# A transformer layer with 32 routed experts: the third batch routed earlier, the first block table built earlier, a shared product moved behind the last heads

### What does this kernel compute?

```python
x = _layernorm(x + _L0_attn_ref(x, ...), axis=-1)      # 16 heads, RoPE on q and k, softmax(q k^T / 8) v, w_out
flat = x.reshape(B * T, D)                             # 2048 tokens, 128 wide
logits = flat.astype(jnp.float32) @ router_w.T + router_bias
scores = jax.nn.softmax(logits, axis=-1)               # over 32 experts
topk_scores, topk_idx = jax.lax.top_k(scores, TOPK)    # 4 of them
topk_scores = topk_scores / jnp.clip(topk_scores.sum(axis=-1, keepdims=True), 1e-12, None)
h = jax.nn.silu(jnp.einsum('nd,ehd->neh', flat, gate_w)) * jnp.einsum('nd,ehd->neh', flat, up_w)
expert_out = jnp.einsum('neh,edh->ned', h, down_w)
out = (sel * topk_scores[:, :, None]).sum(axis=1)      # sel: the 4 chosen rows of expert_out
out = out + jax.nn.silu(flat @ sgate_w.T) * (flat @ sup_w.T) @ sdown_w.T
x = _layernorm(x + out, axis=-1)
```

### Which lines change?

The ranks of batch 2 (the third) are made in step 1 of slot 30 instead of step 3, its place, slots and gates in steps 2 and 3 of slot 30 instead of steps 0 to 2 of slot 31. The first table's steps go forward by two to four steps, and the result is kept in the second slot behind the last instead of among the shared items. The shared expert's first gate product stands behind the last projection instead of in front of it. For the last batch the division of the gates stands behind the slots. The product that spreads the first table goes to bank 2.

```diff
+        def place_step(b):
+            return (rank_slot(b), 2) if b == LAST_B - 1 else (rank_slot(b) + 1, 0)
-        FULL_SUM, FULL_SPREAD = 1, 5
+        FULL_SUM, FULL_SPREAD = 1, 2
...
-                    if s == rank_slot(n) + 1:
+                    if s == place_step(n)[0]:
                         pe.wait_ge(r_placed, n + 1)
...
-                if p == SLOTS - 2:
+                if p == SLOTS - 3:
                     pe.wait_ge(t_counted, 1)
...
-                if k == SHARED:
-                    pe.wait_ge(t_ready, 1)
...
                 if at == 0:
                     pe.wait_ge(r_placed, LAST_B)
-                    pe.wait_ge(y_added, 2 * (SLOTS - 3) + 1)
+                    pe.wait_ge(y_added, 2 * (SLOTS - 4) + 1)
...
-                    if s == LAST - 1 and j == 1:
-                        shared_gate(0)
...
-                            if s == rank_slot(b):
+                            if s == rank_slot(b) and b < LAST_B - 1:
                                 pe.wait_ge(y_added, 2 * (s - 2) + 1)
                                 route_ranks(b, MISC_1)
-                        if s == SLOTS - 1:
-                            table_turn(0)
-                    if s == SLOTS and j == 1:
+                    if (s, j) == (rank_slot(LAST_B - 1), 1):
+                        pe.wait_ge(y_added, 2 * (s - 3) + 1)
+                        route_ranks(LAST_B - 1, MISC_1)
+                    if (s, j) == (SLOTS - 1, 1):
+                        table_turn(0)
+                    if (s, j) == (SLOTS, 0):
                         table_sum(0)
-
+                    if (s, j) == (SLOTS, 3):
+                        full_spread()
+
+            shared_gate(0)
+            pe.wait_ge(t_ready, 1)
             shared_up(0)
-            full_spread()
...
-                    if j == 0 and s == SLOTS:
+                    if (s, j) == (SLOTS - 1, 2):
                         count_full()
...
-                        if j == 0 and s == rank_slot(b):
+                        early = b == LAST_B - 1
+                        if (s, j) == ((rank_slot(b) - 1, 3) if early else (rank_slot(b), 0)):
                             route_mark()
-                        if j == 1 and s == rank_slot(b):
+                        if (s, j) == (rank_slot(b), 0 if early else 1):
                             route_pick(b)
-                        if j == 2 and s == rank_slot(b):
+                        if early and (s, j) == (rank_slot(b), 1):
+                            route_total()
                             route_weights()
-                        if j == 0 and s == rank_slot(b) + 1:
+                        if (s, j) == (rank_slot(b), 2) and b < LAST_B - 1:
+                            route_total()
+                            route_weights()
+                        if (s, j) == place_step(b):
                             route_clear(b)
-                        if j == 1 and s == rank_slot(b) + 1:
+                        if (s, j) == ((rank_slot(b), 3) if early else (rank_slot(b) + 1, 1)):
                             route_slots(b)
-                        if j == 2 and s == rank_slot(b) + 1:
+                        if (s, j) == ((rank_slot(b), 3) if early else (rank_slot(b) + 1, 2)):
                             route_gates(b)
-                    if j == 1 and s == SLOTS + 1:
+                    if (s, j) == (SLOTS, 1):
                         find_full()
+                    if (s, j) == (SLOTS, 2):
+                        spread_full()
+                    if (s, j) == (SLOTS + 1, 1):
+                        keep_full()
...
                 if k == 2:
-                    keep_full()
...
                     route_pick(LAST_B)
-                    route_weights()
+                    route_total()
                 if k == 3:
                     route_place(LAST_B)
                     route_clear(LAST_B)
                     route_slots(LAST_B)
+                    route_weights()
```

More of the change, by code:

```diff
@@ L1313, in route_pick, with route_total @@
                 chain(nc.vector.tensor_tensor(weights_tok[:], picked[:], soft, ALU.mult))
+            def route_total():
+                chain(nc.vector.tensor_reduce(total, weights_tok[:], AX_X, ALU.add))
             def route_weights():
-                chain(nc.vector.tensor_reduce(total, weights_tok[:], AX_X, ALU.add))
                 chain(nc.vector.tensor_scalar(total, total, 1e-12, None, ALU.max))
@@ L1398, in find_full, with spread_full @@
                                               below[:, 0, 0:1, :].broadcast_to([P, 2, EXPERTS]), ALU.mult))
+            def spread_full():
                 chain(nc.vector.tensor_reduce(table[:, 0:2, 0], table_parts[:, 0:2, 0, :], AX_X, ALU.add))
```

### What did one profiled run look like?

How to read it: one execution, slowest core, us unless ns; L and a number is a source line. 1 busy time by engine, 2 the same in 40 slices (tenths; PEclk the granted TensorE clock), 3 DMA queues, 4 the chain that set the end, 5 groups by cost and what they waited for, 6 DMA issues and landing times.

```text
span 706.3 us, 13661 instructions
## 1 busy us (share of the span) xinstructions
PE 643.0 (91%) x4190; PEld 382.7 (54%) x4190; DVE 512.4 (73%) x1307; ACT 404.2 (57%) x989; POOL 465.6 (66%) x443
## 2 busy tenths in 40 slices
PE   4699999999999998999999999999997898877795
PEld 2355555555555554655565555555554575544552
DVE  6757787877787998687798878779878554555425
ACT  2555665666765555567565656656544256656623
POOL 6167676776666565668888789887273776666640
PEclk9889999999999999999999999999999999999999
DMA  6256544566444444541111221111029233333234
GB/s 230 87 154 225 162 150 152 170 211 209 155 150 148 162 142 160 200 160 43 43 44 46 61 54 47 44 43 43 6 94 367 82 92 99 91 98 93 86 148 183
DMA packets 56006, 87.14 MB, mean 123 GB/s; under 512 B 10240, under 2 KB 25856, under 8 KB 54784
## 3 DMA queue, kind: packets, MB, share of 16 engines
q1 hardware_dynamic: 30736, 37.77, 18.8%
q10 hardware_dynamic: 20592, 38.54, 14.9%
q0 software_dynamic: 4608, 9.97, 3.9%
HBM read 21.76 MB, written 48.76 MB: 100 GB/s over the span
## 4 chain that ended last, share of the span: by engine, by line
PE 64%; DVE 13%; SPq 9%; issue 7%; ACT 5%; DMA 1%; ACTq 0%; DVEq 0%
PE psum L478 14%; PE psum L493 14%; PE psum L464 12%; SPq L421 8%; PE psum L596 4%; DVE neg_max L1226 3%; DVE x_tok L1252 3%; PE psum L512 2%; PE psum L516 2%; PE psum L513 2%; ACT arena L972 2%; PE psum L893 1%; DVE probsT L1234 1%; DVE normed_tok L1155 1%; PE psum L764 1%
## 5 line engine op out<-in xcount | busy, mean ns | idle before, releaser
L972 ACT ACTIVATE arena<-psum,neg_max 128x512 f32<-128x512 f32 x256 | 173.7, 684 | 181.8 <-DVE neg_max L1226 181.8
L1226 DVE TENSOR_REDUCE neg_max<-psum 128x1 f32<-128x512 f32 x256 | 164.7, 685 | 88.5 <-PE psum L464 87.5
L478 PE MATMUL psum<-ident,arena 128*128 128x128 f32 x1024 | 140.6, 281 | 2.0 <-ACT probsT L991 1.9
L493 PE MATMUL psum<-probsT,arena 128*64 128x512 f32 x512 | 138.0, 618 | 0.0
L478 PEld LDWEIGHTS psum<-ident,arena 128*128 128x128 f32 x1024 | 110.3, 141 | 49.7 <-issue 39.9
L1819 POOL DMA_INDIRECT choices<-headT,y_idx x80 | 78.7, 984 | 36.2 <-DVE headT L1614 18.9
L1727 POOL TENSOR_TENSOR qk_flat<-qk_flat,rope_sb 128x512 f32<-128x512 f32 x30 | 38.3, 1278 | 83.8 <-DMA qk_swap<-qk_flat 83.8
L1234 DVE COPY probsT<-psum 128x512 f32<-128x512 f32 x128 | 87.2, 681 | 2.6 <-PE psum L478 2.6
L1741 POOL TENSOR_TENSOR qk_lo<-qk_flat,qk_hi 128x512 fp32r<-128x512 f32 x60 | 77.0, 1284 | 4.7
L991 ACT ACTIVATE probsT<-psum 128x512 f32<-128x512 f32 x128 | 76.2, 595 | 5.1 <-PE psum L478 5.1
L1252 DVE SCALAR_TENSOR_TENSOR x_tok<-psum,inv_sum,x_tok 128x128 f32<-128x128 f32 x256 | 71.5, 342 | 2.0 <-PE psum L596 2.0
(11 more groups left out here) (224 smaller groups left out, 1086.4 us busy)
## 6 DMA issues: line engine op xcount, KB each, us to landing
rows<-shared_sb ACTq DMA_DIRECT2D x36, 1024.0 KB, 6.1
qk_swap<-q_sin SPq DMA_DIRECT2D x120, 64.0 KB
qk_swap<-qk_flat SPq DMA_DIRECT2D x120, 64.0 KB
arena<-in_expert_w SPq DMA_DIRECT2D x4, 1536.0 KB, 13.2
probsT<-rows SPq DMA_DIRECT2D x128, 36.0 KB
arena<-choices SPq DMA_DIRECT2D x4, 1024.0 KB, 7.7
choices<-headT,y_idx POOLq DMA_INDIRECT x80
probsT<-rows SPq DMA_DIRECT2D x16, 72.0 KB
```

Of the source, the lines that this page charges most:

```text
L478: mm = nc.tensor.transpose(psum[:, (TURN_A, TURN_B)[a], i * P:(i + 1) * P], probs[:, 2 * (p % 2) + a, i, j * P:(j + 1) * P], ident[:])
L493: mm = nc.tensor.matmul(psum[HALF_ROWS[a], MIX, :], v_sb[:, j, pair // TILES, col:col + HEAD_DIM], probsT[:, n % 2, a, :], start=(j == 0), ...
L972: nc.scalar.activation(probs[:, 2 * (s % 2) + a, j, :], psum[:, u % SCORE_BANKS, :], ACT.Exp, bias=neg_max[:, s % 2, a, j:j + 1], accum_ou ...
L1226: nc.vector.tensor_reduce(neg_max[:, s % 2, a, j:j + 1], psum[:, u % SCORE_BANKS, :], AX_X, ALU.max, negate=True).then_inc(maxed, 1)
```

### How fast was the old version?

| | value |
|---|---|
| median of three runs | 707.77 us (702.5 to 709.18) |
| the profiled execution: its own time, its span | 708.17 us, 706.3 us |
| TensorE busy | 643.0 us (91%) |
| VectorE busy | 512.4 us (73%) |
| GpSimd busy | 465.6 us (66%) |
| ScalarE busy | 404.2 us (57%) |
| chain that ended last | PE 64%, DVE 13%, SyncE's queue 9%, issue 7%, ACT 5% |
| granted TensorE clock, mean | 0.988 |

### What was predicted before the run?

SyncE's queue of half-block loads was taken as the bound, reached through the attention's end and VectorE's last-batch routing. Gains of 0.4 + 0.9 + 0.4 = 1.7 us gave 706.0 us, range 701.0 to 709.5.

### What happened to the run time?

Change in run time: +0.54%.

With the change the kernel takes 711.14 us (median of 20 runs, 708.22 to 714.29) against 707.43 us (median of 20 runs of before): 1.0054 of before, 95% interval 1.0039 to 1.007, so 3.7 us slower. The forecast was 1.7 us faster. (The ratio is estimated from all runs and is not exactly the quotient of the two medians.) The profiled execution has a span of 710.7 us against 706.3.

The account below looks back on a forecast made before the run.

Parts of the forecast that it names:

- What the change can reach: SyncE's half-block loads, 569.7 to about 664: reached only through the attention's end and VectorE's routing of the last batch.
- The attention's last slots: Slots 30 and 31: TensorE's idle 0.46 us before ranks and 0.48 us before table turn go, together 0.9 us.
- The shared product: Ahead of the last projection: its 1.06 us leaves, but only about 0.4 us is won at the standard deviation.
- The fill of rows: Fill leaves 540.2 to 542.5, where it lay over VectorE's product (0.72 us, 0.3 by its size): 0.4 us back.
- The moved division: Last batch's gates: moving three operations, 0.8 us, only swaps them with others ahead of the same gates.
- The other side: Step 3 of slot 30: slots and gates put VectorE 2.8 us behind, slot 31 does not catch up: 709.5 us.

### Why was the prediction wrong?

The prediction gave 706.0 us (701.0 to 709.5), faster by 1.7; the kernel took 711.14 us, 3.7 us (0.54%) more than before. The main cause: 2.7 us of VectorE's work for the third batch's routing, 0.63 us of slots and three gate operations of 0.69 us, were put together in step 3 of slot 30 (a slot is the attention of one pair of heads, in four steps), ahead of row maxima for which the attention was waiting. With slots and gates alone put back to slot 31 the kernel took 708.61 us instead of 711.14, and with the gate operations spread one to a step it took 708.65; with the shared product put back as well as slots and gates it took 706.97, against 707.00 of the kernel before.

Where the trace of the changed kernel lost its time, up to the first finished gates of the last batch, which come 4.88 us later than before: 4.58 us up to the projection in slot 31, 0.10 from there to the last projection, 0.64 from that to the standard deviation of the norm; and 0.44 us were won behind it.

- **What the change can reach.** The prediction said that the end follows from when SyncE's queue begins to load the half blocks of rows, near 569.7. Right: the 128 loads start 4.25 us later and last the same 96 us, and the span is 4.4 us longer.
- **The attention's last slots, worth 0.9 us. This step failed.** The prediction counted TensorE's waits of 0.46 us ahead of the ranks and 0.48 us ahead of the table turn as gone, and set the gates' departure from slot 31 against their arrival in slot 30. The two waits did go, but others took their place: 1.02 us at the score behind the ranks and 0.82 us at the turns behind the last scores. Even with slots and gates put back to slot 31 the way to that slot was 28.71 us, against 28.30 before the change, so by the traces the 0.9 us were never won. And the 2.1 us of gates do not weigh the same in both places. In step 2 of slot 31 they stand ahead of the last maxima of the attention, where no score is waiting for a bank: TensorE waits 1.01 us there with them and 0.82 us without. In step 3 of slot 30 the pipeline is full: with three score banks, maxima that are late hold back the exponentials (ScalarE idle 3.65 us) and these the next score (TensorE idle 2.26 us). Together with the slow products named next, the move costs 4.17 us on the way to slot 31 by the two traces, of which the medians show 2.5. That the wait of 1.02 us comes from the earlier pick, which is slower there, was not tested by a run.
- **The clock, a term that was left out.** Behind the 2.26 us wait the granted clock was 0.57 over 4 us, at the 1.2 GHz level from 509 to 511, and one step's turns and mixes took 1.97 and 1.79 us instead of 1.09 and 1.08: 1.6 us more. With five unused products put into the wait the clock stayed at 1.00 and these took their usual time. The Trainium skill, "TensorE: Matmul & The Clock Gate", Part 1, says that the gate passes half the pulses by default and that activity releases it. The trace agrees so far: 0.50 after TensorE had stood, and 1.00 again from 512, after it had worked. The 1.6 us are read from the trace; the kernel with the wait filled took 712.02 us and not less, so no time bears them out.
- **The shared product, worth 0.4 us. This step failed too.** The prediction took the product's 1.06 us out of the way of the last projection and kept 0.4 of it. But that projection then waits 0.70 us for the heads, so only 0.28 us is gained ahead of it, and behind it the second silu, and the table load that follows it, come later: from the start of the last projection to the standard deviation it is 5.88 us, 5.24 before the change, 5.03 with the product put back. In sum the move costs 0.57 us in the traces. With the product put back alone the kernel took 710.26 us, too near 711.14 for the times to tell.
- **The fill of rows, worth 0.4 us.** Right in size: the product of VectorE over which the fill lay took 0.29 us instead of 0.72, and from the standard deviation to the first finished gates it is 12.60 us instead of 13.04. The Trainium skill, "SBUF — State Buffer", section "Who interferes with whom", says that a VectorE operation with both inputs in SBUF contends with a GpSimd operation that reads SBUF; this product is one, and the trace agrees.
- **The moved division.** Forecast as worth nothing. The same three operations stand behind the slots instead of ahead of them, in front of the same gates; no run tried them alone.
- **The other side.** The prediction named this mechanism as its strongest rival, with VectorE 2.8 us behind, scores and exponentials waiting for it, and 709.5 us. It was the case, and 1.6 us too small against the measured 711.14. It held neither the clock nor the product's delay.

With slots, gates and product all put back, and the rest of the change kept, the kernel took 706.97 us against 707.00 of before (1.0003, 0.9976 to 1.0031): these two places carry the loss as far as can be measured. The times share it out roughly: 2.5 us by slots and gates. That kernel alone is already within noise of before (1.0017, 0.9989 to 1.0045), so what the product costs in time is not told.

In the trace with all three put back the last batch's gates are still 1.04 us late: 0.38 us up to slot 31, 0.59 from there to the last projection, 0.22 won up to the standard deviation, and 0.29 lost behind it, where the fill of rows lies over VectorE's pick again (0.56 and 0.58 us for its two operations). No time shows this 1 us, and no run took the earlier pick and ranks away, so its cause stays open.

### What carries over to other kernels?

Work that is put into an idle-looking gap of one engine costs by what stands behind it in that engine's queue: read which wait ends last in the new step, not the sum of a slot. In a pipeline that is full, side work goes in pieces shorter than the slack of one step; together, the same 2.7 us of work cost 2.9 us more on the way to slot 31 than with its gate operations spread, by the two traces. A wait that is removed is a gain only if no other takes its place: here waits of 0.46 and 0.48 us went, and waits of 1.02 and 0.82 us came near them. And behind a wait of TensorE of about 2 us, look at the granted clock before pricing it: here the products behind it ran at half clock and took 1.6 us more, elsewhere a wait of that length cost no clock.

### What did the runs show of the hardware?

The clock fell around a wait of 2.26 us that followed 10 us (494.97 to 505.01) in which TensorE stood only 0.2 us. When it fell was not fixed: in the changed kernel the score products right behind the wait still ran at full speed and the slow ones began 1.2 us after the wait's end, while with the product put back the first score products were already slow (0.61 and 0.63 us for 0.50 and 0.40, timeline of TensorE, product back):

```profile
504.57 0.61 PE L468 MATMUL psum<-qk_hi,qk_lo 64*128 64x512 f32 x2 [2.27 <-ACT arena L979]
504.97 0.63 PE L468 MATMUL psum<-qk_lo,qk_hi 64*128 64x512 f32 x2
```

With the wait filled the clock did not fall at this place. But not every wait of this length costs the clock: in the kernel before, a wait of 2.05 us for rows ended at 633.00 and the granted clock was 1.00 from 628 to 640, while in the changed kernel one of 1.80 us ended at 377.39 and the clock was 0.74 from 380 to 384.

A product of 128x512 in fp32 with a 128x128 identity took 0.9 us (five in 4.56 us, in ten matmul records), twice what the experiment had reckoned. The trace of the changed kernel had such a figure already: the shared expert's products of 128x512 start 0.86 us apart.

VectorE's pick of the third batch (a compare and a product of 128x128) took 0.93 and 1.38 us in step 0 of slot 30 under GpSimd's tensor operations, 0.49 and 1.03 us a step later in the kernel before, also under them, and 0.23 and 0.29 us for the last batch with GpSimd at rest. The two operations that place its ranks took 0.39 and 0.74 us under GpSimd's fill of rows, and 0.14 and 0.28 us before the change, when that fill was done. So moving the routing earlier put it under GpSimd's work and made these four operations about 1.5 us longer. Timeline of VectorE, kernel after:

```profile
491.04 0.93 DVE L1317 TENSOR_SCALAR picked<-marked 128x128 f32<-128x128 f32 x1
492.00 1.38 DVE L1319 TENSOR_TENSOR weights_tok<-picked,scores_r 128x128 f32<-128x128 f32 x1
...
498.50 0.39 DVE L1348 TENSOR_TENSOR next_row<-counted,route_sb 128x32 f32<-128x32 f32 x1
498.81 0.74 DVE L1349 TENSOR_TENSOR slot_of<-slot_of,picked 128x128 f32<-128x128 f32 x1
...
545.29 0.23 DVE L1317 TENSOR_SCALAR picked<-marked 128x128 f32<-128x128 f32 x1
```
